# Query and key rows of an attention kernel built by projection instead of by a trip through DRAM, with VectorE's side work cut into pieces

### Which function is being tuned?

```python
xn = layernorm(layernorm(x)) * gamma + beta
q, k, val = xn @ Wq + bq, xn @ Wk + bk, xn @ Wv + bv      # 16 heads of 8 columns
p = sinusoidal_encodings(512, 128) @ Wpos
AC = einsum('bihd,bjhd->bhij', q + u, k)
BD = relative_shift(einsum('bihd,jhd->bhij', q + v, p))   # a row of 513, read back in rows of 512
attn = softmax((AC + BD) / sqrt(128))
x = x + einsum('bhij,bjhd->bihd', attn, val) @ Wf + bf
h = gelu(layernorm(x) @ ternary(W_fc).T)
out = x + (layernorm(h) * ln_w + ln_b) @ ternary(W_proj).T
```

### What was edited?

The trips of q, k and positions through DRAM are gone. The columns of `Wq`, `Wk` and `Wpos` are laid out on the host in groups of four heads, each group four times over in 128 columns, so that one projection writes the rows of four heads, in four copies, into the 128 partitions. There are four projections of q and four of k for each batch. ScalarE takes the high parts straight from the bank, and VectorE the low parts (`query_lo`, `key_lo`). The rows of k for each single head are copied within SBUF, into a buffer that is zero on all other rows. The side work of VectorE is split up and called after each single sum (`during`) instead of at three places of a unit, and the order of the bank's uses is a new one.

```diff
-BANK_USES = [(1, "start", "tern", "gamma"), (4, "start", "tern", "fc_t"), (5, "start", "tern", "proj_t"),
...
+BANK_USES = [(1, "start", "tern", "gamma"), (1, "start", "vals", "v"), (2, "start", "rows", "q1"), (4, "start", "rows", "k1"),
+             (4, "end", "rows", "q2"), (5, "end", "tern", "fc_t"), (5, "end", "tail", "h0"), (6, "start", "tail", "h1"),
+             (6, "end", "tern", "proj_t"), (6, "end", "post", "sums"), (7, "start", "tail", "h2"), (7, "end", "tail", "h3"),
+             (8, "start", "rows", "k2"), (8, "end", "post", "heads"), (9, "start", "tail", "proj"), (9, "end", "post", "attn_out"),
+             (10, "start", "rows", "q3"), (11, "start", "rows", "k3"), (11, "end", "prep", "xn_t"), (12, "start", "prep", "q0"),
+             (12, "end", "post", "x2_t"), (13, "start", "post", "fc0"), (13, "end", "post", "fc1"),
+             (14, "start", "post", "fc2"), (14, "end", "post", "fc3"), (15, "start", "prep", "k0")]
...
-            def load_q(b, k):
-
-                slot = k // 2 % RING
-                sp.wait_ge(q_stored, b * 64 + 64)
...
-                for i in range(2):
-                    sp.dma_start(q_rows[64 * i:64 * i + 64, slot, :].bitcast(F32),
-                                 at(q_dram, b)[k + i].unsqueeze(1).to_broadcast([4 * HD, 2, S])).then_inc(q_loaded[slot], 16)
...
+                sp.dma_start(k_rows[i:P:GROUP, i, :].bitcast(F32),
+                             k_group[i:P:GROUP, (k - 1) // GROUP % 2, :].bitcast(F32)).then_inc(k_loaded[i], 16)
...
+            def query_rows(body, b, g):
+
+                act.wait_ge(aux_filled, bank_index(body, f"q{g}") + 1)
+                nc.scalar.activation(qv_rows[:, g % 2, :], aux_ps[:], ACT.Identity, bias=bqv_g[:, g:g + 1]).then_inc(q_hi, 1)
+                nc.scalar.activation(qu_rows[:, g, :], aux_ps[:], ACT.Identity, bias=bqu_g[:, g:g + 1]).then_inc(q_hi, 1)
+
+            def key_rows(body, b, g):
+
+                act.wait_ge(aux_filled, bank_index(body, f"k{g}") + 1)
...
+                nc.scalar.activation(k_full[:], aux_ps[:], ACT.Identity, bias=bk_lo_g[:, g:g + 1], scale=lo_strip).then_inc(k_hi, 1)
...
+                nc.scalar.activation(k_group[:, g % 2, :], aux_ps[:], ACT.Identity, bias=bk_g[:, g:g + 1]).then_inc(aux_free, 1)
...
+            def query_lo(b, g, which):
+
+                lo = slice(64, P)
+                rows, bias = ((qv_rows[lo, g % 2, :], bqv_g), (qu_rows[lo, g, :], bqu_g))[which]
+                dve.wait_ge(q_hi, (b * GROUPS + g) * 2 + 2)
+                nc.vector.scalar_tensor_tensor(rows, aux_ps[lo, :], bias[lo, g:g + 1], rows.bitcast(F32),
+                                               ALU.add, ALU.subtract).then_inc(qv_ready if which == 0 else aux_free, 1)
+
+            def key_lo(body, b, g):
+
+                rows = k_group[:, g % 2, :]
+                dve.wait_ge(k_hi, b * GROUPS + g + 1)
+                dve.wait_ge(aux_free, bank_index(body, f"k{g}") + 1)
+                nc.vector.scalar_tensor_tensor(rows, rows.bitcast(F32), lo_sign, k_full[:], ALU.mult, ALU.add).then_inc(k_ready, 1)
...
-                    sum_tile(b, k, 0)
-                    sum_tile(b, k, 1)
-                    in_middle(b, o)
-                    await_operands(b, k, 2)
-                    subtract_max(b, k, 0, LAG_SCORE)
-                    sum_tile(b, k, 2)
-                    await_operands(b, k, 3)
-                    subtract_max(b, k, 1, LAG_SCORE)
-                    sum_tile(b, k, 3)
-                    at_end(b, o)
+                    for it in range(T):
+                        if it >= 2:
+                            await_operands(b, k, it)
+                            subtract_max(b, k, it - 2, LAG_SCORE)
+                        sum_tile(b, k, it)
+                        if has_units(b):
+                            during(b, o, it)
...
-                elif use == "q":
-                    last = nc.tensor.matmul(aux_ps[:], wq_sb[:], xq_t[:], start=True, stop=True)
...
+                elif use[0] == "q":
+                    last = nc.tensor.matmul(aux_ps[:], four(wq_sb, int(use[1])), xq_t[:], start=True, stop=True)
+                elif use[0] == "k":
+                    last = nc.tensor.matmul(aux_ps[:], four(wk_sb, int(use[1])), xn_t[:], start=True, stop=True)
...
+def group_columns(w):
+
+    cols = np.ascontiguousarray(w).reshape(D, GROUPS, 1, GROUP, HD).transpose(0, 1, 2, 4, 3)
+    return np.ascontiguousarray(np.broadcast_to(cols, (D, GROUPS, 4, HD, GROUP)).reshape(D, GROUPS * P))
```

More of the change, by code:

```diff
@@ L41 @@
 GUESSED = SCALED + 3
-BANK_USES = [(1, "start", "tern", "gamma"), (4, "start", "tern", "fc_t"), (5, "start", "tern", "proj_t"),
[L47 to L54, removed]
+BANK_USES = [(1, "start", "tern", "gamma"), (1, "start", "vals", "v"), (2, "start", "rows", "q1"), (4, "start", "rows", "k1"),
[5 more added lines that the diff above has]
+             (14, "start", "post", "fc2"), (14, "end", "post", "fc3"), (15, "start", "prep", "k0")]
+PROLOGUE_USES = ["xn_t", "q0", "k0", "v"]
 PROLOGUE = -1
 N_POST_W = 2 + 2 * FT
-N_PREP_W = 10
+N_PREP_W = 7
 def fixed(b):
@@ L108, in newton_body, with uses @@
     return not fixed(b) or 0 <= b < B
+def uses(b):
+    if draining(b):
+        return sorted(BANK_USES, key=lambda use: (7, 1, 0) if use[3] == "sums" else (use[0], use[1] == "end", -1))
+    return BANK_USES
 def body_uses(b):
@@ L114, in body_uses @@
         return PROLOGUE_USES
-    does = {"tern": has_tern(b), "vals": has_vals(b), "prep": has_prep(b), "post": has_post(b), "tail": has_tail(b)}
-    return [name for _, _, work, name in BANK_USES if does[work] and not (draining(b) and name == "proj")]
+    does = {"tern": has_tern(b), "rows": has_units(b), "vals": has_vals(b), "prep": has_prep(b), "post": has_post(b), "tail": has_tail(b)}
+    return [name for _, _, work, name in uses(b) if does[work] and not (draining(b) and name == "proj")]
 def bank_index(b, name):
@@ L181, in build @@
         o_sum = sb("o_sum", [P, S])
-        x_post = sb("x_post", [P, T, D])
-        x_last = x_prep
+        x_post = [sb(f"x_post{i}", [P, T, D]) for i in range(2)]
         x2n = sb("x2n", [P, T, D])
+        v_new = x2n
         x2n_t = sb("x2n_t", [P, S])
@@ L188, in build @@
         y_out = sb("y_out", [P, T, D])
-        wq_sb, wk_sb, wv_sb, wf_sb, wpos_sb = (sb(f"{n}_sb", [P, D]) for n in ("wq", "wk", "wv", "wf", "wpos"))
+        wq_sb, wk_sb = (sb(f"{n}_sb", [P, GROUPS * P]) for n in ("wq", "wk"))
+        wv_sb, wf_sb = (sb(f"{n}_sb", [P, D]) for n in ("wv", "wf"))
         fc_w = sb("fc_w", [P, F])
@@ L198, in build @@
         cols = sb("cols", [P, 22])
-        bq_c, u_c, v_c, bqu_c, bqv_c, bk_c, gamma_c, beta_c = (cols[:, i:i + 1] for i in range(8))
+        gamma_c, beta_c, lo_strip, lo_sign = (cols[:, i:i + 1] for i in range(4))
+        row_cols = sb("row_cols", [P, 7, GROUPS])
+        bq_g, u_g, v_g, bk_g, bqu_g, bqv_g, bk_lo_g = (row_cols[:, i, :] for i in range(7))
         ln_w_c, ln_b_c = cols[:, 8:12], cols[:, 12:16]
@@ L297, in x_of @@
         def x_of(batch):
-            return x_last if fixed(batch) and batch == B - 1 else x_post
+            return x_post[batch % 2]
         def first_of(which, batch):
@@ L346, in load_x @@
                 if not (isinstance(b, int) and b == 0):
-                    sp.wait_ge(k_stored, b * 32)
+                    sp.wait_ge(aux_free, bank_index(b - 2, "xn_t") + 1)
                 sp.dma_start(x_prep[:], at(x, b).rearrange("(p t) d -> p t d", p=P)).then_inc(x_loaded, 16)
[L350 to L358, removed]
@@ L371, in load_k @@
-            def load_k(b, k):
[L373 to L376, removed]
+            def load_k(b, k):
+                n = unit(b, k, 1)
+                if n is None:
+                    return
+                i = (k - 1) % GROUP
+                g = turn(b, k, 1, GROUP)
+                if i == 0:
+                    sp.wait_ge(k_ready, g + 1)
                 if not (isinstance(n, int) and n < RING):
@@ L422, in body @@
                                          ).then_inc(shifted_read[slot], 16)
[L424 to L429, removed]
+                    load_k(b, k)
                     if has_prep(b) and k == 0:
                         load_x(b + 1)
-                    if has_post(b) and o == 8:
-                        if has_tail(b) and not draining(b):
-                            sp.wait_ge(aux_free, bank_index(b, "proj") + 1)
+                    if has_post(b) and o == 2:
+                        if b >= 3:
+                            sp.wait_ge(aux_free, bank_index(b - 1, "proj") + 1)
                         sp.dma_start(x_of(b - 1)[:], at(x, b - 1).rearrange("(p t) d -> p t d", p=P)).then_inc(post_x_loaded, 16)
@@ L617, in in_middle @@
             def in_middle(b, k):
-                if has_prep(b) and k == 10:
-                    prep_split(b + 1, "q", 1, bqv_c)
                 if has_post(b) and not newton_body(b) and k == 11:
@@ L627, in in_middle, with before_copies, after_copies @@
```

(185 more changed lines are left out.)

261 lines of the change are left out of this document (107 added, 154 removed).

### What did one profiled run look like?

One profiled execution on the slowest core, in us unless ns is written; L12 is line 12 of the kernel. 1 busy time (PEld: TensorE's weight loads), 2 busy tenths in 40 slices (PEclk: granted clock), 3 DMA queues, 4 the chain that ended last, 5 costly groups with the idle time before them and its releaser, 6 DMA issues.

```text
span 1023.4 us, 15785 instructions
## 1 busy us (share of the span) xinstructions
PE 839.5 (82%) x4844; PEld 535.5 (52%) x4844; DVE 723.0 (71%) x2101; ACT 656.5 (64%) x1166; POOL 131.0 (13%) x355
## 2 busy tenths in 40 slices
PE   2477877888888978889799887988889888998866
PEld 0354544555555555655465555655456555565535
DVE  5276756777777768778677768678588777787834
ACT  3356755676777667667676757667676766766543
POOL 5101000230111101220011301211012201101000
PEclk9779989999999999999999989999899998999979
DMA  6799999999999999999999999999999999999700
GB/s 122 253 349 333 349 359 323 341 337 355 335 321 348 334 351 331 336 303 357 334 330 320 340 357 309 340 318 339 322 330 326 322 353 317 337 339 348 240 0 21
DMA packets 107459, 316.63 MB, mean 309 GB/s; under 512 B 17776, under 2 KB 19440, under 8 KB 107376
## 3 DMA queue, kind: packets, MB, share of 16 engines
q1 hardware_dynamic: 104400, 314.96, 91.4%
q10 hardware_dynamic: 2976, 0.66, 0.3%
HBM read 165.88 MB, written 149.68 MB: 308 GB/s over the span
## 4 chain that ended last, share of the span: by engine, by line
DMA 38%; PE 33%; ACT 11%; DVE 9%; SPq 5%; issue 3%; POOL 0%; DVEq 0%; ACTq 0%; POOLq 0%
DMA raw<-raw 28%; PE act_ps L1131 9%; DMA q_rows<-q_split 9%; PE pv_ps L1149 6%; PE act_ps L1103 5%; PE ac_ps L1115 4%; ACT raw L600 4%; PE aux_ps L1034 3%; ACT prob_t L608 3%; SPq L420 2%; PE aux_ps L1022 2%; DVE stats L718 2%; SPq L368 1%; DVE score L811 1%; ACT hid L637 1%
## 5 line engine op out<-in xcount | busy, mean ns | idle before, releaser
L608 ACT ACTIVATE prob_t<-act_ps 128x512 f32<-128x512 f32 x512 | 287.5, 605 | 163.5 <-PE act_ps L1131 156.6
L600 ACT ACTIVATE raw<-act_ps 128x512 f32<-128x512 f32 x512 | 271.3, 609 | 154.6 <-PE act_ps L1103 147.9
L811 DVE TENSOR_SCALAR score<-score,row_max 128x512 f32<-128x512 f32 x512 | 242.2, 493 | 180.7 <-PE ac_ps L1115 121.2
L801 DVE CUSTOM_DVE_ANT_0 score<-ac_ps,score 128x512 f32<-128x512 f32 x512 | 340.9, 685 | 10.2 <-DMA score<-raw 10.2
L1131 PE MATMUL act_ps<-ident,score 128*128 128x128 f32 x2048 | 303.4, 283 | 52.8 <-DVE score L811 43.2
L1131 PEld LDWEIGHTS act_ps<-ident,score 128*128 128x128 f32 x2048 | 246.6, 145 | 159.2 <-issue 77.2
L1115 PE MATMUL ac_ps<-k_rows,q_rows 128*128 128x512 f32 x512 | 238.1, 496 | 18.4 <-DVE row_max L801 15.1
L1103 PE MATMUL act_ps<-pos_rows,q_rows 128*128 128x512 f32 x512 | 170.0, 435 | 49.7 <-DMA q_rows<-q_split 49.7
L1103 PEld LDWEIGHTS act_ps<-pos_rows,q_rows 128*128 128x128 f32 x512 | 94.7, 199 | 133.5 <-issue 61.0
L1149 PE MATMUL pv_ps<-prob_t,v_cols 128*32 128x512 f32 x1024 | 142.7, 633 | 0.8 <-ACT prob_t L608 0.8
L1115 PEld LDWEIGHTS ac_ps<-k_rows,q_rows 128*128 128x128 f32 x512 | 95.4, 197 | 51.9 <-DVE row_max L801 40.4
(11 more groups left out here) (117 smaller groups left out, 559.7 us busy)
## 6 DMA issues: line engine op xcount, KB each, us to landing
raw<-raw SPq DMA_DIRECT2D x256, 513.0 KB, 6.3
score<-raw SPq DMA_DIRECT2D x256, 512.0 KB, 6.5
q_rows<-q_split SPq DMA_DIRECT2D x128, 128.0 KB, 7.0
q_split<-split SPq DMA_DIRECT2D x32, 256.0 KB, 4.8
k_rows<-k_split SPq DMA_DIRECT2D x256, 32.0 KB, 5.7
k_split<-split SPq DMA_DIRECT2D x16, 256.0 KB, 5.4
x_prep<-L_attn_x SPq DMA_DIRECT2D x9, 256.0 KB, 5.7
x_post<-L_attn_x SPq DMA_DIRECT2D x7, 256.0 KB, 6.4
```

The costliest lines, as they stand in the source:

```text
L600: nc.scalar.activation(raw[:, k % 2, it, 1:ROW], act_ps[it][:], ACT.Copy).then_inc(raw_copied, 1)
L608: nc.scalar.activation(prob_t[:, prob_slot((k - LAG_EXP) % H), jt, :], act_ps[jt][:], ACT.Exp, scale=SCALE).then_inc(exp_done, 1)
L801: nc.vector.tensor_tensor_reduce(out=s, in0=ac_ps[it % 2][:], in1=s, scale=1.0, scalar=LOWEST, op0=ALU.add, op1=ALU.max, accum_out=row_max ...
L811: nc.vector.tensor_scalar(s, s, row_max[:, c:c + 1], None, ALU.subtract).then_inc(shifted_max, 1)
```

### What were the times without the change?

| what | value |
|---|---|
| time, median | 1026.1 us |
| the profiled execution's own time | 1025.52 us |
| its span in the profile | 1023.4 us |
| TensorE matmul (PE) busy | 839.5 us, 82% |
| VectorE (DVE) busy | 723.0 us, 71% |
| ScalarE (ACT) busy | 656.5 us, 64% |
| GpSimd (POOL) busy | 131.0 us, 13% |
| moved by DMA | 316.63 MB, mean 309 GB/s |
| chain that ended last | DMA 38%, PE 33%, ACT 11%, DVE 9% |
| mean granted TensorE clock | 0.948 of full speed |

### Faster or slower?

Run time went up by 1.6%.

The kernel after takes 1044.3 us (median of four executions), against 1026.1 us for the kernel before (median of three in the same rounds). The ratio of the means is 1.016, with a 95% interval of 1.010 to 1.022: it is slower by 1.6%, where 962 us was forecast. The profiled execution took 1047.15 us, its span is 1045.4 us, and its mean granted TensorE clock is 0.964, higher than the 0.948 before, so the clock is not what made it slower. A few executions far from the rest, one of the kernel before at 1579.4 us among them, lie outside all comparisons here.

The account below looks back on a forecast made before the run. Transfers set the pace before; TensorE would likely bind after, at 111 to 113 us a batch instead of about 120. Saving 7 to 9 us on each of eight batches, some 64 us, gave 962 us, between 925 and 1005.

Parts of the forecast that it names:

- the transfers set the pace before: Steady middle, 400 to 520 us: DMA engines busy 0.99 at 330 GB/s; net 29.4 MB removed worth 89 us if bytes alone count.
- TensorE would be next, at 111 us of 120: Steady batch: 48 more projection matmuls add 7.5 us, so TensorE, not transfers at 109 us a batch, likely binds.
- a batch would take 111 to 113 us: Steady batches: about 120 us each falls to 111 to 113, saving 7 to 9 us on each of eight, some 64 us.
- 60 had been counted: q and k projections on TensorE: 48 more matmuls at 1.25 us each make 60 us, 7.5 us a batch.
- 66 had been counted: Low parts on VectorE: 96 passes of about 0.69 us make 66 us, 8.3 us a batch, bringing VectorE to 98 us.
- TensorE's waits would go with the q loads: TensorE in steady batches: its present waits for q loads disappear with those loads; no separate size given.
- smaller pieces would help: VectorE's side work: smaller pieces let transposes follow sums sooner; no separate size given.
- the start of the kernel: Prologue: loses two trips through DRAM but waits for larger weights; nothing counted for it.
- The way to the other side: Auxiliary bank shared by eight more projections: in-order VectorE waits for ScalarE and TensorE; 1063 us; slower by over 2%: 0.06.
- both additions: TensorE's 60 us of projections and VectorE's 66 us of low parts, both landing on the chain against 89 us saved.

### Why was the prediction wrong?

**The main cause.** The changed kernel is held by the work of its engines and the order in which they wait for each other, at a level that lies above the time of the kernel before. With the raw score transfers cut to half in both kernels, so that transfers no longer bind, the kernel before takes 981.0 us and the changed one 1037.0 us, which is 56 us or 5.7% more. The kernel before stood at 1026 us because its transfers held it 45 us above its engines' limit. The change took bytes away, and filled those 45 us and 11 more with engine work in a new order. That the engines alone hold it is seen from its steady batch: 119.8 us with half the raw bytes, 119.5 us with the k copy issued earlier, 119.7 us as it is. Most of the addition is the row work itself (the projections, activations and low parts that make the rows of q and k): with the copy early, cutting that work to 16 of 512 columns took the batch from 119.5 to 114.4 us, where the engines of the kernel before alone reach 112.8.

**That the transfers set the pace before: right in part, but their price was three times too high.** It was said that 29.4 MB less at 330 GB/s are worth 89 us if the bytes alone set the time. With 24.8 MB less in the q and k trips, and nothing else changed, the kernel before took 1003.5 us, some 26 us less: 1.1 us for each MB instead of 3.0. And no cut of bytes could have saved much more than the 45 us down to the engines' limit. The share of 0.99 in the steady window was read as a pipe that is full. But the time of a packet is not fixed: a packet of 4,096 bytes of the shifted reads took 159 ns in the median, before and after, but in the steady batches 207 ns in the mean before and 240 ns after, as the slowest 5% took over 458 ns before and over 692 ns after. So these reads filled 0.45 of the 16 engines' time before and 0.51 after, with the same bytes a batch, and the share stayed high while the rate fell (0.93 at 299 GB/s after). Why the slow packets got slower stays open. In the Trainium skill the page Perfetto Trace Analysis, section Identifying the Most-Contended Engine, says that with 16 DMA engines their occupancy misleads, and that the use of the memory bandwidth should be read instead. The trace agrees: 330 GB/s fell to 299, by 9%, while the share fell by 6%.

**That TensorE would be next, at 111 us of 120, and a batch would take 111 to 113 us: this is the step that failed.** 103.8 us of busy time in a window plus 7.5 us for the new projections were taken for the length of a batch, with the idle rest expected to go. But TensorE's idle time was hardly of the transfers' making: a steady batch of the kernel before was 117.7 us (not the 120 us of the window), 102.0 us of it busy, and of the idle rest only 3.6 us waits for q loads. With the raw transfers halved there are still 12.0 us of it, in waits for VectorE's results and for the auxiliary bank, and the batch takes 112.8 us. The row work and the new order come on top of that and not of the busy time: 119.8 us, 7.0 us more. In the changed kernel TensorE is busy for 105.3 us of its 119.7 us batch, and 14.4 us stay idle. The size of the addition was not the fault: the projections took 51.1 us more where 60 had been counted, and TensorE's busy time rose by only 3.3 us a batch, since other matmuls took less (the transposes of the scores 293.8 us instead of 303.4); VectorE's low parts took 72.3 us where 66 had been counted. That the batch grew by 7.0 us over the engines' limit, near the 7.5 us counted for TensorE, is chance as far as the runs show.

**That TensorE's waits would go with the q loads and that smaller pieces would help: half right.** The 49.7 us of waits for q loads are gone. The wait of the transposes for VectorE's subtraction went too, from 43.2 us to 3.3, and so did VectorE's largest two waits for the auxiliary bank (23.7 and 21.5 us). The content scores' wait for VectorE's sums grew from 15.1 to 36.3 us, and TensorE's idle time ahead of the matmuls into the bank from 4.4 to 6.2 us a batch. One wait is of the new order alone: once a batch VectorE stands for 3.4 us ahead of the second residual until TensorE has done the last projection, 20.3 us over six batches; in the kernel before that place had no wait. It is seen in the timeline of the changed kernel (start, length, and in brackets the idle time before and its releaser):

```profile
572.77 0.39 PE L1090 MATMUL aux_ps<-proj_w,hid_t 128*128 128x128 f32 x2
...
573.26 0.69 DVE L912 TENSOR_TENSOR y_out<-x_post,aux_ps 128x512 f32<-128x512 f32 x1 [3.39 <-PE aux_ps L1090]
...
573.63 1.27 ACT L566 ACTIVATE prob_t<-act_ps 128x512 f32<-128x512 f32 x2 [3.31 <-PE act_ps L1202]
```

The third line shows ScalarE waiting as long for transposes, which TensorE makes behind the same projection. In the steady batches the unit (one head of one batch) in which this happens takes 10.6 us, against 6.5 us at the same place before; the next one takes 7.6 instead of 9.2 us. What this wait costs was not measured by itself.

**What was not in the prediction at all: the copy of the k rows is late.** It is issued for the unit before the current one, behind the raw transfers, where the kernel before loads the current unit. The load had been there 7.9 us before its use; the copy is there 1.9 us before it, and TensorE waits 40.7 us for it, though only 1.7 us in a steady batch. The kernel before with only its k load moved one unit later went from 1028.1 to 1051.5 us. In the changed kernel this is a second limit, of nearly the same length as the engines' own. That is why each single cure did next to nothing: the row work cut to 16 of 512 columns on all three engines gave 1041.9 us (its batch 118.0 us, TensorE's wait for the copy grown to 94.8 us), the earlier copy alone 1048.8 us, and both together 1007.8 us. For the start of the kernel nothing had been counted; the first raw copy came at 36.3 us instead of 34.2.

**The way to the other side** was named with the right place (added work on the chain, handed through one bank) but at 1063 us, by setting both additions in full against 89 us of bytes. Slower by over 2% got a chance of 0.06, and within 2%, where the measured 1.6% lies, 0.14. What it lacked was that the saving has a floor: however many bytes go, the kernel cannot pass its engines' limit, which was 45 us away. So it lay near the measured time with too large a saving and too large a cost.

**What stays open.** With the copy issued early, the short row work is worth about 37 us (ratios 1.019 and 0.983). How the 37 us divide between TensorE, VectorE and ScalarE was not measured with the early copy in place. The 1007.8 us of that kernel lie 27 us over the 981.0 us of the kernel before with half the raw bytes; they may be the new order of the side work, what the short operations still cost, or the raw trips at full length, for which VectorE waits 83.7 us there. No run tells these apart.

### What carries over to other kernels?

Before bytes are exchanged for engine work, find how far the next limit is: one run with the suspected resource halved shows it, and here it would have shown 45 us of room for two additions counted at 60 and 66 us. Add engine work to the period that all engines together reach when no transfer holds them (112.8 us a batch here), not to the busy time of one (102.0). When a transfer is replaced, compare its place in the issue order as well as its size, since here the time from landing to first use fell from 7.9 to 1.9 us. And when removing one cost only moves the waits, remove two together before calling either harmless.

### What was not expected of the hardware?

A high share of the DMA engines went with quite different rates: 0.99 at 330 GB/s before, 0.96 at 301 GB/s in the changed kernel with short row work, both with a median of 159 ns for a packet of 4,096 bytes. The 64 KB of a k copy take 6.8 us to land behind the raw transfers, longer than the 6.4 us of a raw transfer of eight times the size, though packets of 2,048 bytes, of which it is made, take 84 ns each in the median. With the raw transfers cut to half the same copy landed in 4.6 us: what else was under way made more of its time than its own size.
